# A PSUM bank of its own for the fourth round's row numbers, made and copied earlier

**Profile.** The page is one execution under the profiler, slowest core; times in us unless marked ns, Lnnn a source line. Parts: engine busy times, 40 slices in busy tenths (PEclk is TensorE's granted clock), DMA queues, the critical chain, the costliest instruction groups (busy, mean ns, idle before and its releaser), DMA issues.

```text
span 299.6 us, 5185 instructions
## 1 busy us (share of the span) xinstructions
PE 251.3 (84%) x1699; PEld 204.2 (68%) x1699; DVE 195.3 (65%) x595; ACT 157.5 (53%) x332; POOL 138.4 (46%) x203
## 2 busy tenths in 40 slices
PE   8998999899978999999998311269699999999990
PEld 4754557666645868989897111238699999999890
DVE  1644456459877658858787788753536866776495
ACT  3645311634386746465323577503537987874454
POOL 6815941733525402444667979047673144443000
PEclk9999999999999999999999655555899999999998
DMA  6960012008065744739200099514346745522665
GB/s 188 302 134 11 0 46 64 0 0 189 23 138 124 154 113 99 166 93 307 77 0 1 4 369 327 188 36 111 80 87 164 204 73 110 124 32 24 165 216 210
DMA packets 33403, 35.59 MB, mean 119 GB/s; under 512 B 10338, under 2 KB 25698, under 8 KB 33122
## 3 DMA queue, kind: packets, MB, share of 16 engines
q1 hardware_dynamic: 29858, 30.90, 36.7%
q0 software_dynamic: 2784, 4.00, 8.1%
q10 hardware_dynamic: 736, 0.38, 0.4%
HBM read 18.16 MB, written 8.19 MB: 88 GB/s over the span
## 4 chain that ended last, share of the span: by engine, by line
PE 60%; DVE 18%; ACT 10%; issue 5%; DMA 3%; POOL 2%; DVEq 0%; POOLq 0%; ACTq 0%; SPq 0%
PE bank L1209 13%; PE bank L1446 8%; PE bank L1657 6%; PE bank L1397 4%; DVE junk L2019 3%; PE bank L1295 3%; PE bank L1366 2%; PE bank L1433 2%; PE bank L1380 2%; ACT bank L1126 2%; PE bank L1304 1%; PE bank L1409 1%; PE bank L1219 1%; PE bank L1244 1%; PE bank L1613 1%
## 5 line engine op out<-in xcount | busy, mean ns | idle before, releaser
L874 POOL DMA_INDIRECT summed_rows<-OUT,idx x14 | 21.8, 1554 | 35.7 <-DVE OUT L2137 33.6
L800 POOL TENSOR_SCALAR var_eps<-mean_var 128x1 f32<-128x1 f32 x32 | 7.2, 225 | 63.1 <-DVE mean_var L1863 62.7
L1446 PEld LDWEIGHTS bank<-VB,PT 128*128 128x128 f32 x256 | 32.4, 192 | 1.5
L1446 PE MATMUL bank<-VB,PT 128*128 128x34 f32 x256 | 30.9, 268 | 0.0
L1209 PE MATMUL bank<-FTH,WUH 128*128 128x256 f32 x94 | 27.9, 297 | 2.5 <-DVE idx L2113 2.5
L1126 ACT ACTIVATE bank<-bank,b_up_c 128x256 f32<-128x256 f32 (+1 forms) x48 | 19.5, 446 | 16.2 <-PE bank L1209 16.2
L1209 PE MATMUL bank<-FTH,WUL 128*128 128x256 f32 x94 | 27.2, 290 | 0.0
L1209 PE MATMUL bank<-FTL,WUH 128*128 128x256 f32 x94 | 27.2, 289 | 0.0
L1870 DVE TENSOR_REDUCE NMF<-bank 128x8 f32<-128x512 f32 x32 | 21.7, 680 | 6.8 <-PE bank L1409 6.7
L1657 PE MATMUL bank<-WDH,MH 128*128 128x256 f32 x80 | 23.8, 297 | 1.2 <-DVE ML L2151 1.2
L864 POOL DMA_INDIRECT XG<-routed_rows,idx x16 | 16.8, 1047 | 16.0 <-DVE idx L2113 11.7
(11 more groups left out here) (340 smaller groups left out, 745.3 us busy)
## 6 DMA issues: line engine op xcount, KB each, us to landing
WDR<-in_L_ffn_W_down SPq DMA_DIRECT2D x8, 640.0 KB
QS<-QH SPq DMA_DIRECT2D x32, 128.0 KB, 3.0
WUR<-in_L_ffn_W_up SPq DMA_DIRECT2D x4, 682.0 KB, 4.9
routed_rows<-X SPq DMA_DIRECT2D x2, 1056.0 KB, 10.0
X<-in_x SPq DMA_DIRECT2D x4, 512.0 KB, 4.9
QS<-QL SPq DMA_DIRECT2D x16, 128.0 KB, 3.0
summed_rows<-X SPq DMA_DIRECT2D x2, 1024.0 KB, 6.0
Y<-summed_rows SPq DMA_DIRECT2D x8, 256.0 KB, 4.6
```

The lines of the kernel that those rows point to most:

```text
L874: pool.indirect_dma_start(summed, bass.IndirectOffsetOnAxis(ap=idx[:, 2 * e + h:2 * e + h + 1].bitcast(U32), axis=0), OUT[:, (2 * e + h) % ...
L1446: last = pe.matmul(o[:, j * 34:(j + 1) * 34], PT[m % 2][:, j, s * P:(s + 1) * P], VB[:, m // 2, j].rearrange("p h d -> p (h d)"), start=Tr ...
```

**Starting point.**

| what | value |
|---|---|
| time, median of 3 | 301.29 us (300.68 to 308.36) |
| profiled execution: its time, its span | 301.49 us, 299.6 us |
| mean granted TensorE clock | 0.922 of full |
| PE, DVE, ACT, POOL busy | 84%, 65%, 53%, 46% of the span |
| chain that ended last | PE 60%, DVE 18%, ACT 10%, issue 5%, DMA 3%, POOL 2% |
| PE busy, 212.00 to 214.00 us | 0.00 of 2.00 us |
| granted clock, 210:212, 212:214, 214:216, 216:218, 218:220 us | 1.00, 1.00, 0.79, 0.50, 0.86 |
| granted clock, 220:230, 230:250, 250:270, 270:290 us | 1.00 in each |

**Task.**

```python
x = layernorm(x + gated_linear_state_space(x))      # h = h @ A + u_t @ Bm over 1024 steps
x = layernorm(x + cross_attention(x, ctx))          # 16 heads, 64 context rows
x = layernorm(x + experts(x))

def experts(x, Wr, br, W_up, b_up, W_down, b_down): # 8 experts in 4 groups of 2
    xf = x.reshape(2048, 256)
    Sm = softmax(xf @ Wr + br, axis=-1)
    G_t, idx_t = top_k(Sm.T, 256)                   # every expert picks its 256 tokens
    idx = idx_t.T
    tokens = xf[idx]
    mid = silu(einsum('keh,ehf->kef', tokens, W_up[group]) + b_up[group])   # f = 682
    out = einsum('kef,efh->keh', mid, W_down) + b_down
    return zeros_like(xf).at[idx].add(G_t.T[..., None] * out)
```

**Patch.** The fourth round's `idx` leaves bank 7 for bank 3, behind the first expert's first rows and ahead of `dn` 0. PE makes it after `gt` 1, ahead of `up` (0, 2), where it came after that step. DVE makes `lh` and copies the row numbers ahead of the low half of `up` (0, 1), where the one came after that and the other after the low half of `up` (0, 2).

```diff
         for k in range(PAIRS):
             product(("ids", k), (6, 5, 3, 4)[k])
-            product(("idx", k), 7)
+            if k < PAIRS - 1:
+                product(("idx", k), 7)
...
             if step == ("gt", 0):
                 product("first_rows", 3)
+            if step == ("gt", 1):
+                product(("idx", PAIRS - 1), 3)
...
                 if (kind, *at) == ("up", 0, 1):
                     slot_numbers(PAIRS - 1)
-                if (kind, *at) == ("up", 0, 2):
+                if (kind, *at) == ("gt", 1):
                     row_numbers(PAIRS - 1)
...
                 if step[0] == "up":
-                    middle_low(*step[1:])
                     if step == ("up", 0, 1):
                         by_slot(PAIRS - 1)
-                    if step == ("up", 0, 2):
                         by_row(PAIRS - 1)
+                    middle_low(*step[1:])
                     if step[2] == 1 and LOW_BY_DVE <= e + 1 < E:
                         down_low(e + 1)
```

**Estimate beforehand.** TensorE's order of work was taken to set the pace where the change acts; 2.3 us of wait plus 1.66 us of clock, less some 0.3 us of new waits, gave 301.3 - 3.7 = 297.6 us, range 296.2 to 300.0.

**After the run.** The edit saved 0.88% of the run time.

| | before | changed |
|---|---|---|
| median | 300.9 us (5 runs, from 299.81) | 298.45 us (5 runs, from 297.39) |
| ratio, 95% interval | | 0.9912 (0.9884 to 0.9940) |
| span of the profiled execution | 299.6 us | 296.6 us |
| mean granted clock | 0.922 | 0.926 |

The ratio says 2.6 us less, between 1.8 and 3.5.

The account below looks back on a forecast made before the run.

Parts of the forecast that it names:

- forecast as 2.3: TensorE at expert 1's first product: resumes at about 211.75 us instead of 214.05 us, 2.3 us saved.
- 1.66 us, at three chances in four: Up and down products behind the standstill: 0.57 + 1.09 = 1.66 us more if the clock stays up.
- twelve up products in 1.43 us: Up products behind the standstill: twelve took 2.00 us there against 1.43 us later, giving 0.57 us.
- The feared return of the wait: VectorE, waiting for row numbers, delays tokens' low half and down products; wait returns, clock falls: about 301.5 us, no gain.
- the saving should reach the end: From 220 us to the last scatter: TensorE is busy nearly without a break, so the saving carries through.
- some 0.3 us for all new waits: Small new waits, place not named, take back some 0.3 us of the saving.
- forecast saving of 3.7 us: Whole kernel: 301.3 - 3.7 = 297.6 us, from the wait, the clock and small new waits.

**Why the prediction was right, and where its sum was off.**

**What decided the time.** The main cause is a standstill of TensorE that the change removes, with the clock that it cost. Before, the first product of expert 1 waited 2.48 us for VectorE's copy of the fourth row numbers, since both used bank 7 and the copy stood behind the low half of the third up step. In the changed kernel that product starts 8.08 us after the first up product of the experts, before 10.43: 2.35 us, forecast as 2.3. With the edit's order alone (numbers left in bank 7) the kernel took 297.77 us and started that product on the tokens' low half too; with the bank alone it took 298.81 us, and two waits of 0.40 and 0.54 us stood in place of the long one (the kernel before, beside both, took 301.78 us). Either part ends the long wait. The copy's early place is enough to leave none; the bank of its own is not needed beside it.

**The clock.** The prediction gave 1.66 us, at three chances in four, to a clock that would no longer fall to 0.50 behind the standstill. Right: the granted clock stays at 1.00 from 214 to 220 us. From expert 1's first product to the end of the first down step it took 6.98 us before and takes 5.51: 1.47 us. With the wait left in the kernel before and only filled by ten products that nobody reads, the same stretch took 5.49 us at 1.00 and the kernel 299.54 us, by the ratio about 1.2 us less than the kernel before, so it was the idle time that brought the clock down. The forecast took as its yardstick twelve up products in 1.43 us from a later stretch; here they take 1.68, and the 21 down products 2.51 instead of 2.57, which is the difference of 0.19 us. The Trainium skill, "TensorE: Matmul & The Clock Gate", section "What's actually happening", gives the gate two states, half and full rate, and lets activity release it; the windows of 0.50 and 1.00 agree.

**The new order on VectorE cost nothing.** The feared return of the wait, VectorE held up for the row numbers ahead of the second low half, did not come: the copy ended at 210.14 us, and that low half started at 210.24 us, 0.02 us after its high half was ready.

**The step that was off: "the saving should reach the end".** The sum's 2.3 and 1.66 measured 2.35 and 1.47, 3.82 us together, and 3.80 us of it were still there when the last expert's data were ready. Then 0.88 us went back at the last scatter, where the forecast had set aside some 0.3 us for all new waits. So the median came to 298.45 us (ratio 0.9912, 2.6 us less, between 1.8 and 3.5) instead of 297.6 us: inside the range, though the forecast saving of 3.7 us is more than these runs allow. In a second set of runs the same kernel took 297.55 us (ratio 0.9882, some 3.6 us less, between 2.6 and 4.5). That the second median meets the forecast of 297.6 us so closely is luck: in its trace, too, 0.74 us went back at the last scatter (4.10 us won when the data were ready, 3.36 when it was issued), and 0.26 us of the gain lie in expert 0's up products (3.29 us against 3.55), which the change leaves as they are.

**Where the 0.88 us went.** GpSimd is not on the path where the change acts, and its gathers did not come sooner by as much as TensorE did: they ended at 219.08 us against 220.15, while the first expert's results were there from 216.74 us on. So the first scatters came late against VectorE's work, and the second issue of an expert fell behind the start of VectorE's subtraction that makes the low half of the next down weights. The timeline of the changed kernel, GpSimd, then VectorE:

```profile
221.40 2.58 POOL L877 DMA_INDIRECT summed_rows<-OUT,idx  x1 [0.30 <-issue]
...
256.66 3.65 POOL L877 DMA_INDIRECT summed_rows<-OUT,idx  x1 [0.30 <-issue]
...
271.41 1.55 POOL L877 DMA_INDIRECT summed_rows<-OUT,idx  x1 [2.53 <-DMA summed_rows<-OUT,idx]
```

```profile
221.06 1.48 DVE L2160 TENSOR_TENSOR WDL<-WDR,WDH 128x1280 fp32r<-128x1280 f32 x1
...
256.43 1.48 DVE L2160 TENSOR_TENSOR WDL<-WDR,WDH 128x1280 fp32r<-128x1280 f32 x1
...
258.94 1.28 DVE L2197 TENSOR_SCALAR ROWS<-row_id,own_row 128x2048 fp32r<-128x2048 int32 x1
```

An issue of 1.55 us that starts while the subtraction runs is longer by about what is left of it (221.06 + 1.48 - 221.40 = 1.14 us left, 1.03 us longer). It is not the overlap as such: an issue that was there first kept its length. So it was in the kernel before (the two lines below), and with the subtraction moved an issue from 263.63 us kept 1.55 us beside a whole subtraction from 263.67 us.

```profile
241.96 1.55 POOL L874 DMA_INDIRECT summed_rows<-OUT,idx  x1 [0.31 <-issue]
```

```profile
242.67 1.48 DVE L2157 TENSOR_TENSOR WDL<-WDR,WDH 128x1280 fp32r<-128x1280 f32 x1
```

The issue at 256.66 us met the comparison of row numbers (258.94 us) as well and took 3.65 us. A scatter that was caught so also landed late: the one from 221.40 us landed 7.2 us after its start, where the like one took 3.9 us before, and only 1.03 us of that is the longer issue. The load of later down weights is released by the last piece of the same subtraction and starts while that issue still runs; whether it holds up the landing is not shown by itself. From the waits of the DMA queue (us in total, times, longest us) and its timeline in the changed kernel:

```profile
SPq L493 <- DVE WDL L2162: 51.5, 4, 33.5
```

```profile
223.02 0.39 SPq L671 DMA_DIRECT2D WDR<-in_L_ffn_W_down  x1
```

As each expert's scatter waits for the one before to land, the delay is carried from expert to expert until 271.41 us, although the last data were ready at 269.79 us. With the subtraction, and so the load behind it, moved behind the third up step for experts 1, 3 and 5, every issue but the first took 1.54 or 1.55 us, the last expert's first scatter followed its data by 0.73 us instead of 1.48, and the kernel took 296.68 us against 297.55 us of the changed kernel run beside it. So the subtraction's place is what cost the time at the end; how much of it went by the longer issues and how much by the later landings stays open. The Trainium skill, "SBUF — State Buffer", section "Who interferes with whom", states that a VectorE instruction with two SBUF inputs contends with a GpSimd instruction that reads SBUF, and that the issue order decides who blocks. The subtraction agrees: it stretched issues that began after it (221.40 us), and with the standstill filled an issue from 221.84 us kept its 1.55 us though a subtraction began at 222.90 us. But the subtraction took 1.48 us in either order, so only the issue was ever seen held up. The comparison of row numbers doesn't fit an order of issue: it stretched an issue that had begun before it (last section), and there the measurement decides.

**What to carry to other kernels.**

A small copy that releases a PSUM bank belongs in its engine's list where its input is ready, not where its number in the loop puts it; what it holds up is the next user of the bank, and a bank of its own is only the second way out. Count a wait of TensorE with the clock behind it: here 2.35 us of waiting cost 3.82 us, while the two waits of 0.40 and 0.54 us with the bank alone left the clock at 1.00. When TensorE gets earlier, ask which engines don't move with it: GpSimd, with its own list of gathers, fell out of step with VectorE and gave 0.88 us back some 50 us later.

**What the runs showed that was not expected.**

- A scatter's issue on GpSimd takes 1.55 us alone and up to 3.65 us beside VectorE. The subtraction of two SBUF operands stretched it only where it began first; the comparison of row numbers (2048 columns, 1.28 us) also where it began after: with the bank alone an issue at 266.26 us took 2.47 us and ended at 268.73 us, just behind the comparison (267.37 to 268.64 us). Of the subtraction only the tail ran beside it (its main part to 266.32 us, its last piece of 128x256 from 266.24 us for 0.48 us), 0.5 us at most, too little for 0.92 us more.
- The first rise of the clock does not lie at the same place in every trace: the same 18 up products of expert 0 took 3.11 to 3.62 us in eight profiles. Comparing two traces by absolute times would have put that down to the edit.
